# Value products of four chunks issued together at every fourth step, with six buffers of probabilities

## The chip, the cores and the metric

The kernel runs on one core of a Trainium2 chip. The metric is the device time of one execution in microseconds (us); the number given for a kernel is the median of several runs. Engines: PE (TensorE, matmuls), PEld (its weight loads, which overlap PE), DVE (VectorE), ACT (ScalarE), POOL (GpSimd), SP (SyncE, which issues the DMAs).

## The reference

One decoder layer on 16 sequences of 56 tokens with 128 features, all in float32, in three parts:

```
x = x + mamba2(layernorm(x))                       # two heads of 128, state 64, convolution of 4 taps
x = x + cross_attention(layernorm(x), context)     # 16 heads of 8; context 16 x 1500 x 128; mask
x = x + ffn(layernorm(x))                          # self-attention of 16 heads, then 8 experts, top 2
```

The change is in the second part. For each sequence (batch entry) it computes

```
scores = Q K^T / sqrt(8)           # 16 heads, 56 queries, 1500 keys
scores = where(mask == 0, -1e-9, scores)
att    = softmax(scores)
out    = att V                     # then the output projection
```

In the inputs that are run the mask is all ones.

## The kernel before

The cross-attention is one software pipeline over the 16 batch entries, called batches here. The 1500 keys of a batch are 12 chunks of 125 (`NC`, `CK`), and one chunk is one step: `iteration(i)` runs over steps s = 0 to 11. In the steps of batch i, PE also works for the next two batches. All 16 heads x 56 queries = 896 columns are handled at once.

What PE issues in a step, in this order (function `iteration` under `@block.tensor`, lines 562 to 588):

- `score_product(i, s)`: four matmuls, the transposed scores of chunk s into one of two PSUM double banks `st`. It waits until the exponential of chunk s - 2 has been done. At s = 0 it also waits for `row_done`, the row of negated maxima that ACT copies into `q_stack`.
- `max_product(i + 1, u)`: two of 21 units in most steps (three in step 0, the last in step 9, line 360), 128 x 500 scores each into one of two banks `mx`, whose only use is the maximum over keys. DVE reduces each (line 1008), and the unit after next waits for that.
- `key_product(i + 2, s)` in steps 0 to 2, into the single bank `ms`. ACT reads it (`key_high`, L1287), then DVE (`k_lo`, L896), and only then may the next one be written.
- `den_product(i - 1)` in step 3, into `ms`; DVE takes the reciprocal (L1050).
- `value_product(i + 1, s - 5)` in steps 5 to 7, eight matmuls into `ms`, which ACT copies out (`take_values`, L1293).
- `row_product`, part 0 at the end of step 9 and part 1 at the start of step 11, into `ms`; ACT copies each into `q_stack` (`take_row`, L1299), part 0 after exponential 9 and part 1 ahead of exponential 11.
- `pv_product(i, n)`, the value products of chunk n: eight pairs of heads, each one product of 125 x 32 by 125 x 112 that runs as two matmuls (16 in all), accumulated in bank `pv`. It reads the probabilities that ACT left in `p_sb[n % PB]`. In even steps from 2 on PE issues chunks s - 2 and s - 1 at the end of the step; chunks 10 and 11 go at the end of step 0 of the next iteration.

ACT computes the exponentials (`exponentials`, lines 1301 to 1305), one per step, of all 896 columns; the one of chunk s first waits until the value product of chunk s - PB has been done. After chunk 11's value product, DVE multiplies the bank `pv` by a mask (`u_mask`, L1045, at the end of its step 0), POOL folds it (`u_col`, L1569), and `den_product` of step 3 reads that. SP loads the context and stacks the keys of batches to come. In the last batch (i = 15), where no maxima, keys or values of later batches are left, PE issues parts of what follows the loop (`first_half_stage`, line 551): the output projection of half the tokens in step 1, then the input, the queries and keys and the values of the self-attention.

The order on each engine is written out by hand; engines are kept together by semaphores alone. Most matmuls are recorded at L427, the line of the helper `mm`, so groups of them are told apart by their tiles.

Of the kernel before, what the change touches and what calls it, by code (L numbers as in the profile page):

```python
# [25 lines left out]
B, S = 16, 56  # L26
# [6 lines left out]
NC = CTX // CK  # L33
# [21 lines left out]
NF = FI // 128  # L55
SCALE = float(DK) ** -0.5
LN_EXP = "natural_log_exp_and_others"
PB = 4


PAIRS = [(t, 2 * VH * (4 * r + t), 2 * S * (4 * r + t), r) for r in range(2) for t in range(4)]
# [66 lines left out]
def wait(eng, sem, value):  # L128

    if not isinstance(value, int) or value > 0:  # L130
        eng.wait_ge(sem, value)
# [7 lines left out]
def build(nc, x, ctx_t, mask_t, mask_rows, cst_d, mw_d, xw_d, fw_d, w13_d, conv_w, small, rows, out):  # L139
    es, context, early, query, cross, late = (ExitStack() for _ in range(6))  # L140
    with es:
        def sb(name, shape, dt=F32, where=es):
            return where.enter_context(nc.sbuf_tensor(name, shape, dt))
# [82 lines left out]
        query.close()  # L226
        p_sb = [sb(f"p{i}", [CK, HQ], where=cross) for i in range(PB)]
        kept_rows = sb("kept_rows", [128, NT, CTX], U8, cross)
# [81 lines left out]
        def bc(ap, shape, *at):  # L310

            for i in at:
                ap = ap.unsqueeze(i)
            return ap.broadcast_to(shape)
# [4 lines left out]
        def split(ap):  # L319

            return ap.rearrange("p (h n) -> p h n", h=2)
# [38 lines left out]
        def units_of_step(s):  # L360

            return range(3) if s == 0 else range(2 * s + 1, min(2 * s + 3, NU))
# [62 lines left out]
        def _(pe):  # L425
            def mm(o, lhs, rhs, start=True, stop=True):
                return pe.matmul(o, lhs, rhs, start=start, stop=stop, skip_group_check=True)  # L427


            def key_product(b, n):  # L430

                if n == 0:
                    wait(pe, ctx_in[b.parity], b.buffer_count(16))
                    if b.reg is None and b.k == 1:
                        wait(pe, v_done, NKB)
                    elif b.reg is not None or b.k > 1:
                        wait(pe, row_done, b.plus(-1).count(2))
                else:
                    wait(pe, k_lo_done, b.count(NKB, n))
                mm(ms[:, 0:KB], wk_t, ctx_sb[b.parity][:, n * KB:(n + 1) * KB]).then_inc(k_ps, 1)  # L440

            def value_product(b, n):

                if n == 0:
                    if b.reg is None and b.k == 0:
                        wait(pe, k_lo_done, NKB)
                    else:
                        wait(pe, k_lo_done, keys_read(b.plus(1)))
                        wait(pe, inv_done, b.plus(-1).count(1))
                else:  # L450
                    wait(pe, v_done, b.count(NKB, n))
                for c in range(4):
                    s = (4 * n + c) * CK
                    last = mm(ms[0:CK, c * D:(c + 1) * D], ctx_sb[b.parity][:, s:s + CK], wv_t)
                last.then_inc(v_ps, 1)

            def max_product(b, u):

                t, k = divmod(u, NKB)
                if u == 0:  # L460
                    wait(pe, q_blk_done, b.plus(1).count(1))
                    wait(pe, k_hi_done, b.plus(1).count(NKB))
                wait(pe, mx_read, b.count(NU, u - (2 if b.reg is None and b.k == 0 else 1)))
                mm(max_bank(b, u)[:, 0:KB], q_blk[b.parity][:, t * 128:(t + 1) * 128],
                   k_hi[b.parity][:, k * KB:(k + 1) * KB]).then_inc(mx_ps, 1)

            def row_product(b, n):

                wait(pe, neg_done, b.count(2, n + 1))
                if n == 1:  # L470
                    wait(pe, row_done, b.count(2, 1))
                elif b.reg is None and b.k == 0:
                    wait(pe, k_lo_done, 2 * NKB)
                else:
                    wait(pe, v_done, b.plus(1).count(NKB))
                ts = range(4) if n == 0 else range(4, NT)
                for t in ts:
                    last = mm(ms[0:1, (t - ts[0]) * 128:(t - ts[0] + 1) * 128], col(neg_max, t), ident_r[:, :])
                last.then_inc(row_ps, 1)

            def score_product(b, s):

                p = b.parity
                if s == 0:
                    wait(pe, stacked[p], b.buffer_count(16 * 3 * NG))
                    wait(pe, q_stack_done, b.plus(1).count(1))
                    wait(pe, row_done, b.plus(1).count(2))
                wait(pe, exp_done, b.count(NC, s - 1))
                for q in range(NG):
                    last = mm(st[s % 2][0:CK, q // 2, (q % 2) * GQ:(q % 2 + 1) * GQ],  # L490
                              k_stack[p][:, q, s * CK:(s + 1) * CK], q_stack[p][:, q * GQ:(q + 1) * GQ])
                last.then_inc(st_ps, 1)

            def pv_product(b, s):

                wait(pe, exp_done, b.count(NC, s + 1))
                if s == 0:
                    wait(pe, masked_done, b.count(1))
                    wait(pe, v_done, b.plus(1).count(NKB))
                for t, vc, qc, r in PAIRS:  # L500
                    last = mm(pv[32 * t:32 * t + 32, 2 * S * r:2 * S * (r + 1)], v_sb[b.parity][:, s, vc:vc + 32],
                              p_sb[s % PB][:, qc:qc + 2 * S], start=(s == 0 and r == 0), stop=(s == NC - 1))
                last.then_inc(pv_done, 1)

            def den_product(b):

                wait(pe, fold_done, b.plus(1).count(1))
                wait(pe, k_lo_done, keys_read(b.plus(3)))
                wait(pe, inv_done, b.count(1))
                mm(ms[:, 0:2 * S], spread, u_col[:, :, :].rearrange("p a q -> p (a q)")).then_inc(den_ps, 1)  # L510
# [40 lines left out]
            def first_half_stage(s):  # L551

                if s == 1:
                    output_product(0)
                if s == 7:
                    attention_input(0)
                if s == 9:
                    query_key_products(0)
                if s == 11:
                    self_value_products(0)  # L560

            def iteration(i):
                for s in range(NC):
                    units = units_of_step(s) if i.plus(1).within(B) else ()
                    if s == ROW_STEPS[1] and i.plus(1).within(B):
                        row_product(i.plus(1), 1)
                    if i.within(B):
                        score_product(i, s)
                    for u in units[:2]:
                        max_product(i.plus(1), u)  # L570
                    if s < NKB and i.plus(2).within(B):
                        key_product(i.plus(2), s)
                    for u in units[2:]:
                        max_product(i.plus(1), u)
                    if s == 3 and i.plus(-1).within(B):
                        den_product(i.plus(-1))
                    if 5 <= s < 5 + NKB and i.plus(1).within(B):
                        value_product(i.plus(1), s - 5)
                    if s == ROW_STEPS[0] and i.plus(1).within(B):
                        row_product(i.plus(1), 0)  # L580
                    if s == 0 and i.plus(-1).within(B):
                        for n in (NC - 2, NC - 1):
                            pv_product(i.plus(-1), n)
                    elif s > 0 and s % 2 == 0 and i.within(B):
                        for n in (s - 2, s - 1):
                            pv_product(i, n)
                    if i.reg is None and i.k == B - 1:
                        first_half_stage(s)
# [119 lines left out]
            row_product(b0, 1)  # L708

            pipeline(pe, iteration)  # L710


# [154 lines left out]
        def _(dv):  # L867
# [161 lines left out]
            def mask_probs(b, s):  # L1029
# [4 lines left out]
                if s == 0:  # L1034
                    dv.wait_ge(masked_prob_done, spreads)
                dv.copy_predicated(p_sb[s % PB][:, :].rearrange("p (h q) -> p h q", h=H),
                                   bc(key_masked[:, s, :], [CK, H, S], 1),
# [240 lines left out]
        def _(ac):  # L1278
# [22 lines left out]
            def exponentials(b, s, masked):  # L1301
                wait(ac, st_ps, b.count(NC, s + 1))
                wait(ac, pv_done, b.count(NC, s - PB + 1))
                ac.activation(split(p_sb[s % PB][:, :]), st[s % 2][0:CK, :, 0:HALF], ACT.Exp) \  # L1304
                    .then_inc(raw_exp if masked else exp_done, 1)
# [459 lines left out]
```

## Time and profile before

| | |
|---|---|
| median of 3 runs | 679.73 us (679.31 to 680.08) |
| the profiled execution | 683.72 us |
| its span in the trace | 681.9 us |
| mean granted clock of PE | 0.932 |
| the cross-attention loop | about 111 to 506 us of the span |

The profile has one page and several views of the trace. The page gives the busy time of each engine and the chain of work that ended last, which is followed back from the last instruction; a view by stretch gives busy times and PE's granted clock; a timeline gives merged instructions in order of time. Starts of matmuls are recorded and their ends modelled, so durations of successive rows overlap, and the distance of two starts says more than a duration.

### The profile page before, as it was taken

The numbers are of one execution on the slowest core, as the hardware profiler recorded it, in microseconds if no ns is written. First come the engines' busy times: TensorE is split into PE (matmuls) and PEld (weight loads), VectorE is DVE, ScalarE is ACT, GpSimd is POOL, SyncE is SP. The second block draws the span as 40 slices with busy tenths as digits, with TensorE's granted clock in tenths as the row PEclk, the third lists the DMA queues.
The fourth block names the chain that finished last, engine by engine and source line by source line (L and its number), as shares of the span: only waits on it lengthen the run. The fifth ranks groups of instructions, "written<-read, shape, count | busy, mean of one in ns | idle before, by whom it ended". The sixth has DMA issues, their size and how long they took to land.

```text
span 681.9 us, 16048 instructions
## 1 busy us (share of the span) xinstructions
PE 618.2 (91%) x6202; PEld 458.1 (67%) x6202; DVE 419.3 (61%) x873; ACT 342.2 (50%) x469; POOL 130.0 (19%) x106
## 2 busy tenths in 40 slices
PE   2999698999999999999999999999987889989997
PEld 1566444766766766776776776777766734579996
DVE  5760546676676676677677677666446513686564
ACT  1312252566666656656656656655663624425421
POOL 3400166022022022022022112101131512420000
PEclk9999785999999999999999999999995657979999
DMA  8061051165366367357347446526003000000001
GB/s 300 39 142 51 0 109 30 46 138 134 95 135 153 79 130 170 77 113 180 90 99 171 110 113 138 127 56 137 2 1 124 0 1 1 1 1 1 1 1 28
DMA packets 15325, 56.70 MB, mean 83 GB/s; under 512 B 4022, under 2 KB 6199, under 8 KB 15028
## 3 DMA queue, kind: packets, MB, share of 16 engines
q1 hardware_dynamic: 15284, 56.15, 34.2%
q8 instruction: 26, 0.43, 0.3%
q14 instruction: 15, 0.12, 0.1%
HBM read 18.81 MB, written 0.46 MB: 28 GB/s over the span
## 4 chain that ended last, share of the span: by engine, by line
PE 67%; DVE 14%; ACT 9%; issue 6%; DMA 2%; SPq 0%; POOL 0%; DVEq 0%; ACTq 0%; POOLq 0%
PE st L427 25%; PE mx L427 15%; PE ms L427 15%; PE pv L427 11%; DVE part_max L1008 5%; ACT p L1304 3%; ACT q_stack L1299 2%; DMA ctx<-in_ctx_t 2%; DVE inv L1050 1%; DVE k_lo L896 1%; DVE f_inv L1107 1%; ACT k_hi L1287 1%; DVE dt L939 1%; ACT L1510 0%; DVE xn L883 0%
## 5 line engine op out<-in xcount | busy, mean ns | idle before, releaser
L1008 DVE TENSOR_REDUCE part_max<-mx 128x1 f32<-128x500 f32 x329 | 208.5, 673 | 99.5 <-PE mx L427 94.2
L1304 ACT ACTIVATE p<-st 125x896 f32<-125x896 f32 x192 | 176.0, 918 | 97.6 <-PE st L427 92.9
L427 PE MATMUL st<-q_stack,k_stack 97*125 97x224 f32 x768 | 135.9, 299 | 6.1 <-ACT q_stack L1299 6.1
L427 PE MATMUL mx<-k_hi,q_blk 128*128 128x500 f32 x329 | 120.3, 427 | 5.3 <-DVE part_max L1008 2.0
L427 PEld LDWEIGHTS st<-q_stack,k_stack 97*125 97x125 f32 x768 | 100.8, 189 | 30.6 <-issue 30.1
L427 PE MATMUL pv<-p,v 125*32 125x112 f32 x3072 | 93.6, 262 | 0.0
L427 PEld LDWEIGHTS pv<-p,v 125*32 125x32 f32 x3072 | 70.3, 109 | 27.6 <-issue 22.7
L427 PEld LDWEIGHTS mx<-k_hi,q_blk 128*128 128x128 f32 x329 | 54.1, 193 | 27.4 <-DVE part_max L1008 25.7
L1569 POOL TENSOR_TENSOR u_col<-u_mask 128x112 f32<-128x112 f32 x16 | 7.5, 470 | 318.1 <-DVE u_mask L1045 317.3
L427 PE MATMUL ms<-ctx,xw 128*128 128x500 f32 x96 | 53.9, 645 | 12.8 <-DVE k_lo L896 8.0
L896 DVE SCALAR_TENSOR_TENSOR k_lo<-ms,xw,k_hi 128x500 fp32r<-128x500 f32 x48 | 35.3, 735 | 27.7 <-ACT k_hi L1287 27.7
L427 PEld LDWEIGHTS ms<-xw,ctx 128*125 128x125 f32 x384 | 48.1, 187 | 5.3 <-ACT v L1293 3.2
L427 PE MATMUL ms<-xw,ctx 128*125 128x128 f32 x384 | 50.5, 274 | 0.0
L1287 ACT ACTIVATE k_hi<-ms,xw 128x500 fp32r<-128x500 f32 x48 | 32.6, 678 | 34.1 <-PE ms L427 34.1
L1293 ACT COPY v<-ms 125x512 f32<-125x512 f32 x48 | 28.4, 591 | 39.5 <-PE ms L427 39.5
L427 PE MATMUL st<-fqb_hi,w_hi 128*128 128x448 f32 x128 | 41.6, 386 | 1.0 <-DVE h_t L1244 1.0
L1510 ACT ACTIVATE ffn_t<-st 128x448 f32<-128x448 f32 x32 | 17.3, 545 | 40.2 <-PE st L427 35.4
L427 PEld LDWEIGHTS ms<-ctx,xw 128*128 128x128 f32 x96 | 17.7, 202 | 23.5 <-DVE k_lo L896 19.6
L1244 DVE TENSOR_TENSOR h_t<-ffn_t,st 128x448 f32<-128x448 f32 x32 | 19.5, 619 | 18.7 <-ACT ffn_t L1510 18.7
L1551 POOL TENSOR_TENSOR q_blk<-q_all,cst 128x896 fp32r<-128x896 f32 x16 | 27.1, 1692 | 9.8 <-ACT q_all L1364 8.6
L427 PEld LDWEIGHTS st<-fqb_hi,w_hi 128*128 128x128 f32 x128 | 24.9, 195 | 3.8 <-DVE h_t L1244 1.7
L1559 POOL TENSOR_TENSOR q_stack<-q_parts,cst 96x896 fp32r<-96x896 f32 x16 | 26.8, 1677 | 3.2 <-POOL q_blk L1551 3.0
(208 smaller groups left out, 746.0 us busy)
## 6 DMA issues: line engine op xcount, KB each, us to landing
k_stack<-k_hi SPq DMA_DIRECT2D x128, 187.5 KB, 4.5
ctx<-in_ctx_t SPq DMA_DIRECT2D x16, 750.0 KB, 4.1
k_stack<-k_lo SPq DMA_DIRECT2D x64, 187.5 KB, 4.5
w<-in_w SPq DMA_DIRECT2D x1, 2048.0 KB, 8.1
fw<-in_fw SPq DMA_DIRECT2D x1, 1029.0 KB, 14.8
conv_sb<-in_conv_w SPq DMA_DIRECT2D x1, 768.0 KB
xw<-in_xw SPq DMA_DIRECT2D x1, 516.0 KB, 10.4
mw<-in_mw SPq DMA_DIRECT2D x1, 450.5 KB, 8.8
```

Source lines behind the costliest of these rows:

```text
L427: return pe.matmul(o, lhs, rhs, start=start, stop=stop, skip_group_check=True)
L896: dv.scalar_tensor_tensor(out=k_lo[b.parity][:, c], in0=ms[:, 0:KB], scalar=bk_col, in1=k_hi[b.parity][:, c].bitcast(F32), op0=ALU.add, op ...
L1008: dv.tensor_reduce(part, scores, AX, ALU.max).then_inc(mx_read, 1)
L1244: dv.tensor_tensor(h_t[m % 2][:, n, :], silu_a[g % 2], st[g % 2][:, 1, 0:HALF], ALU.mult) \
L1287: ac.activation(k_hi[b.parity][:, n * KB:(n + 1) * KB], ms[:, 0:KB], ACT.Identity, bias=bk_col) \
L1293: ac.copy(dst[:, :, :, 0:DK], ms[0:CK, :].rearrange("p (c h e) -> p c h e", c=4, e=DK)) \
L1299: ac.copy(q_stack[b.parity][3 * GR:STK, c], ms[0:1, 0:c.stop - c.start]).then_inc(row_done, 1)
L1304: ac.activation(split(p_sb[s % PB][:, :]), st[s % 2][0:CK, :, 0:HALF], ACT.Exp) \
L1510: ac.activation(silu_a[g % 2], st[g % 2][:, 0, 0:HALF], ACT.Silu).then_inc(sig["silu"], 1)
L1551: po.tensor_tensor(q_blk[b.parity][:, :].rearrange("p (h q) -> p h q", h=H), bc(q_all[:, bass.ds(b.count(S), S)].bitcast(F32), [D, H, S], ...
L1559: po.tensor_tensor(q_stack[b.parity][0:3 * GR, :].rearrange("p (g h q) -> p g h q", g=NG, h=GH), bc(q_parts[:, :, bass.ds(b.count(S), S)]. ...
L1569: po.tensor_tensor(u_col[:, :, :], u_mask[:, :, 0:S], u_mask[:, :, S:2 * S], ALU.add) \
```

## The change

The number of probability buffers goes from 4 to 6, and the value products are issued four chunks at a time, at the end of steps 4 and 8 and of step 0 of the next iteration, instead of two at a time at the end of steps 2, 4, 6, 8, 10 and 0. The exponential of chunk s then waits for the value product of chunk s - 6. Number and operands of all instructions stay the same.

```diff
-PB = 4
+PB = 6
+PG = 4
@@ iteration of the tensor engine
                     if s == 0 and i.plus(-1).within(B):
-                        for n in (NC - 2, NC - 1):
+                        for n in range(NC - PG, NC):
                             pv_product(i.plus(-1), n)
-                    elif s > 0 and s % 2 == 0 and i.within(B):
-                        for n in (s - 2, s - 1):
+                    elif s > 0 and s % PG == 0 and i.within(B):
+                        for n in range(s - PG, s):
                             pv_product(i, n)
```

## Rows read from the trace of the kernel before

**Rows 1.** The page: busy time with its share of the span, and the chain by engine.

```profile
PE 618.2 (91%) x6202; PEld 458.1 (67%) x6202; DVE 419.3 (61%) x873; ACT 342.2 (50%) x469; POOL 130.0 (19%) x106
...
PE 67%; DVE 14%; ACT 9%; issue 6%; DMA 2%; SPq 0%; POOL 0%; DVEq 0%; ACTq 0%; POOLq 0%
```

**Rows 2.** Busy time by stretch; in the end PE's granted clock, DMA share, GB/s.

```profile
core 0: us, PE busy (x) PEld busy (x) DVE busy (x) ACT busy (x) POOL busy (x), PEclk, DMA share, GB/s
101.00:104.00 3.00, 2.47 (x6) 0.94 (x6) 3.00 (x7) 0.20 (x1) 2.92 (x3) 1.00 1.01 212
104.00:107.00 3.00, 1.92 (x7) 1.13 (x8) 2.96 (x6) 0.00 (x0) 2.94 (x2) 0.52 0.22 42
...
105.00:130.00 25.00, 21.36 (x165) 14.56 (x169) 16.97 (x31) 10.31 (x14) 8.57 (x4) 0.74 0.01 3
305.00:330.00 25.00, 23.77 (x302) 17.86 (x301) 17.18 (x31) 15.66 (x21) 3.75 (x3) 1.00 0.53 123
```

**Rows 3.** Timeline of PE over one batch: start, duration, instructions, [idle before, releaser].

```profile
309.81 0.97 PE L427 MATMUL pv<-p,v 125*32 125x112 f32 x32
...
311.93 0.69 PE L427 MATMUL st<-q_stack,k_stack 97*125 97x224 f32 x4 [0.40 <-ACT q_stack L1299]
...
314.09 0.97 PE L427 MATMUL pv<-p,v 125*32 125x112 f32 x32
314.99 0.70 PE L427 MATMUL st<-q_stack,k_stack 97*125 97x224 f32 x4
...
318.54 1.10 PE L427 MATMUL ms<-ctx,xw 128*128 128x500 f32 x2 [0.65 <-DVE k_lo L896]
...
324.62 0.99 PE L427 MATMUL mx<-k_hi,q_blk 128*128 128x500 f32 x2
325.46 1.03 PE L427 MATMUL ms<-xw,ctx 128*125 128x128 f32 x8
...
327.25 1.06 PE L427 MATMUL ms<-xw,ctx 128*125 128x128 f32 x8
328.24 0.97 PE L427 MATMUL pv<-p,v 125*32 125x112 f32 x32
...
329.68 0.63 PE L427 MATMUL mx<-k_hi,q_blk 128*128 128x500 f32 x2
330.15 1.03 PE L427 MATMUL ms<-xw,ctx 128*125 128x128 f32 x8
330.94 0.68 PE L427 MATMUL st<-q_stack,k_stack 97*125 97x224 f32 x4
...
332.91 0.70 PE L427 MATMUL st<-q_stack,k_stack 97*125 97x224 f32 x4
...
336.73 0.69 PE L427 MATMUL st<-q_stack,k_stack 97*125 97x224 f32 x4 [0.30 <-ACT q_stack L1299]
```

**Rows 4.** Timeline of DVE in steps 2 and 3 of the same batch.

```profile
317.74 0.74 DVE L896 SCALAR_TENSOR_TENSOR k_lo<-ms,xw,k_hi 128x500 fp32r<-128x500 f32 x1 [0.52 <-ACT k_hi L1287]
318.40 1.25 DVE L1008 TENSOR_REDUCE part_max<-mx 128x1 f32<-128x500 f32 x2
320.39 0.74 DVE L896 SCALAR_TENSOR_TENSOR k_lo<-ms,xw,k_hi 128x500 fp32r<-128x500 f32 x1 [0.74 <-ACT k_hi L1287]
321.44 1.27 DVE L1008 TENSOR_REDUCE part_max<-mx 128x1 f32<-128x500 f32 x2 [0.31 <-PE mx L427]
```

**Rows 5.** Timeline of ACT in steps 9 to 11: the two row copies.

```profile
309.69 0.57 ACT L1299 CAST q_stack<-ms 1x512 fp32r<-1x512 f32 x1
310.29 0.92 ACT L1304 ACTIVATE p<-st 125x896 f32<-125x896 f32 x1
311.23 0.47 ACT L1299 CAST q_stack<-ms 1x384 fp32r<-1x384 f32 x1
```

**Rows 6.** Narrow timelines of PE inside one group of 32 value matmuls.

```profile
303.47 0.47 PE L427 MATMUL pv<-p,v 125*32 125x112 f32 x12
...
303.85 0.47 PE L427 MATMUL pv<-p,v 125*32 125x112 f32 x12
304.25 0.37 PE L427 MATMUL st<-q_stack,k_stack 97*125 97x224 f32 x1
```

**Rows 7.** Timeline of PE at the end of the loop.

```profile
504.82 0.97 PE L427 MATMUL pv<-p,v 125*32 125x112 f32 x32
```

## The prediction

> **What bounds the kernel now.** The page comes first: PE is busy for 91% of the span, DVE for 61%, and PE holds 67% of the chain that ended last, DVE 14%, ACT 9% [rows 1]. That invites the reading "PE is the bound", so the question is where the other third of the chain lies. The table by stretch comes next: in the cross-attention loop the granted clock is 1.00 and PE is busy 23.77 of 25.00 us [rows 2], so each batch has some idle time. The timeline of PE shows where. I call the score products of chunk s "st s", the maximum products mx, the products in `ms` key 0 to 2 (steps 0 to 2) and v0 to v2 (steps 5 to 7), and all value products of one step a group. One batch runs from st 0 at 311.93 to st 0 at 336.73 [rows 3], 24.80 us. Three parts of it matter:
>
> - Steps 0 to 3: PE waits 0.65 us before key 2 (318.54) for `k_lo` [rows 3]. Each key product waits for ACT's and then DVE's read of the one before, so what delays key 1 delays key 2, and with it the `k_lo` at 320.39 on DVE [rows 4].
> - Steps 5 to 7: v0, v1 and v2 share one bank, which ACT must empty each time. v0 (325.46) to v1 (327.25) is 1.79 us. v1 to v2 (330.15) is 2.90, since a group stands between them, at 328.24 [rows 3].
> - Steps 9 to the next 0: ACT sets the pace. It does exponential 9, a row copy (309.69), exponential 10, a row copy (311.23), and st 0 at 311.93 waits for that last copy after 0.40 us of idling [rows 3, 5]. The group at 309.81 lies inside this stretch, so it costs nothing there.
>
> **What a group costs.** Two chunks are 32 matmuls, eight waves of four. In the group that st follows at 304.25, the second wave starts at 303.47 and the sixth at 303.85 [rows 6]: 0.38 for four waves, 0.095 for one. The eighth then starts at 304.04, and leaving the group takes 0.21. From its first wave to the next st a group takes 0.90 (314.09 to 314.99 [rows 3]). Four chunks in one have eight more waves and still one exit: 0.90 + 8 x 0.095 = 1.66, which is 0.76 more. The trace has no group of 64, so the bounds are 1.59 (one wave time of the exit hidden) and 1.80 (no gain over two groups); I take 1.66, as chunk follows chunk inside today's groups at the same pace.
>
> Three of six groups a batch disappear. Each merger saves an exit, 2 x 0.90 - 1.66 = 0.14. Entering after a key or v product costs 0.20 (v1 to the group 0.99, v2 at 330.15 to st at 330.94 0.79 [rows 3]), and two such entries go. So PE's own work falls by 3 x 0.14 + 2 x 0.20 = 0.82 us a batch. It is worth what the chain takes of it.
>
> **Step by step through a middle batch**, as shift against the same instruction of before:
>
> 1. Step 0. The group holds chunks 8 to 11 instead of 10 and 11. Exponential 11 is ready, as before. What stands behind it on PE, st 1, an mx pair and key 1, comes 0.76 late; nothing takes this up, because PE runs without a gap from 311.93 to there. `u_mask` on DVE waits for the longer group too, but its maxima of step 1 are as late. Key 1's delay goes through both reads to key 2: 0.76 late.
> 2. Steps 2 and 3. The group of step 2 is gone, so PE reaches the maxima of step 3 earlier than before. DVE takes over as the late one: its `k_lo` of 320.39 is 0.76 late, and the maxima of step 3 are queued behind it. DVE idled 0.31 us before them (321.44), and successive instructions of DVE overlap by 0.08 in their modelled ends (317.74 with 0.74, then 318.40) [rows 4]: 0.76 - 0.31 - 0.08 = 0.37 late. These reads free the banks for mx of step 4: 0.37 late.
> 3. Step 4. Its group, now chunks 0 to 3, starts 0.37 late and lasts 0.76 longer: st 5 is 1.13 late. Before, the mx pair behind st 5 took 0.84 to v0 (324.62 to 325.46), as its second waited for DVE's reads; a free pair takes 0.47 (329.68 to 330.15) [rows 3]. DVE's reads are only 0.37 late, so this wait is gone, and v0 is 1.13 - 0.37 = 0.76 late.
> 4. Step 6. No group. v1 to v2 falls from 2.90 to the 1.79 of v0 to v1, not lower, since ACT's exponential and copy lie between two uses of the bank. That is 1.11 back: v2 is 0.35 early.
> 5. Step 8. The group, chunks 4 to 7, lasts 0.76 longer: st 9 is 0.41 late.
> 6. Step 10. No group. PE idles where it stood; ACT's chain from st 9 (332.91) to the next st 0 (336.73) stays 3.82 [rows 3]. Nothing comes back: the next st 0 is 0.41 late.
>
> So PE does 0.82 us less and the batch takes 0.41 us longer: products are moved out of a stretch in which ACT's chain hid them (step 10) and one in which DVE's did (step 2), into steps in which they delay others.
>
> The buffers. With six, exponential s waits for value product s - 6. At step 10 that is chunk 4, issued in step 8; at step 3 of the next batch it is chunk 9, issued in step 0: always finished. No wait is added, and SP's and POOL's queues keep their order (POOL's fold is 0.76 later, two steps ahead of its use). Price zero; if one bound, an exponential would idle behind a group, at most 0.76.
>
> **The sum.** Batches 1 to 13 have all six items: 13 x 0.41 = +5.3. Batch 0 has no group in step 0, so items 2 and 3 leave v0 about 0.3 late and the rest makes -0.1. Batch 14 issues no key products, so its first delay is mostly absorbed: -0.1. In batch 15 the group of step 0 stands ahead of the output product and the normalization that hangs on it (+0.76, most of it kept), and the last group of the loop, at 504.82 [rows 7], has four chunks: I take +1.2 for the end of the loop, bounds +0.7 and +1.6. Sum: 5.3 - 0.2 + 1.2 = +6.3 us.
>
> The profiled execution took 683.72 us (its span 681.9) and would take 690.0. The median of the runs shown is 679.73, 4.0 lower, and the forecast for it is 686.0. Bounds for a middle batch: -0.35, if step 0's delay were absorbed whole, and +0.8, if item 4 gave back only 0.7.
>
> **A loss by the clock.** From 101 on PE ran maximum products that waited for DVE; from 104 to 107 its mean granted clock is 0.52, and 0.74 over 105 to 130 [rows 2]: 2.4 GHz fell to 1.2 and stayed for 25 x 0.26 / 0.5 = 13 us. The loop of before never fell after that. The changed one gives PE two gaps of about 1 us between st 10 and the next st 0. If the clock fell there once, for as long as it did then, PE would lose up to 6.5 us. Gaps of 0.65 and 0.40 in every batch of before, at 1.00, speak against it. The Trainium skill, "TensorE: Matmul & The Clock Gate", section "A second HAM failure mode: psum-queue depth-cycling", says that small idle gaps between groups of matmuls can make the clock oscillate. The loop of before, with such gaps, does not show it. After the loop PE often runs at half clock, and a loop that ends 6 us later may shift these stretches: I allow 3 us both ways.
>
> **Rivals.**
> - PE is the bound after all: the 0.82 us counts in 15.5 batches, -12.7, 667.0. For it: 91% busy and 67% of the chain. Against it: idle time before st 0 and key 2. 8%.
> - Step 0's delay is absorbed. Place: from key 1 to `k_lo`. It decides whether DVE is the late one there anyway. Then 13 x -0.35 + 1.0 = -3.5, 676.2. Against it: PE waited 0.65 us for just this chain. 8%.
> - Item 4 gives back less, or an exponential waits in spite of six buffers (the edit not doing what it says): 13 x 0.8 + 1.0 = +11.4, 691.1. 8%.
> - The clock falls once inside the loop: 686.0 + 6.5 = 692.5. 6%.
>
> **Numbers.** My forecast has 70%, with its own range 683 to 689; 2% of it lies within 0.2% (1.4 us, about what a measurement of this kernel can tell from no change), and 1% of the absorbed case. Faster: 8 + 7 = 15%. Same: 3%. Slower: 68 + 8 + 6 = 82%. The range 681.5 to 690 leaves out both faster cases and most of the last two.
>
> **What would show it.** The period of the loop is 25.2 to 25.3 us, not 24.8 to 24.9, at granted clock 1.00, with PE busy about 1 us less of 25; 64 matmuls take 1.66 to the next st; v1 to v2 takes 1.79; v0 comes 0.76 later after st 0 than before; st 0 still waits for `q_stack`, and PE idles after st 10. I am wrong if the period is below 24.8 (then step 0's delay does not count), above 25.5, if v1 to v2 stays above 2, or if the clock leaves 1.00 between 130 and 510 us.

## The result: 2% slower, in the direction of the forecast and past its range

The changed kernel's four runs gave 689.69, 692.40, 697.58 and 698.66 us, median 694.99; four runs of before gave a median of 679.90. The ratio is 1.0199, 95% interval 1.0155 to 1.0244, that is 10.5 to 16.6 us more. The forecast was 686.0, range 681.5 to 690. The profiled execution is the slowest of the four: 698.66 us, span 696.9. I call this kernel "changed". All spans below are of single profiled executions.

The page of the changed kernel, busy time and the chain by engine, to be read against [rows 1]:

```profile
PE 612.5 (88%) x6202; PEld 461.8 (66%) x6202; DVE 419.7 (60%) x873; ACT 338.6 (49%) x469; POOL 130.0 (19%) x106
...
PE 73%; DVE 10%; ACT 9%; issue 4%; DMA 2%; SPq 0%; POOL 0%; ACTq 0%; DVEq 0%; POOLq 0%
```

PE works less (612.5 against 618.2 us) and its share of the chain grows (73% against 67%). That fits products that left places where another engine was the late one and went to places where PE is; the timelines below show the places.

The timeline of PE over one batch of the changed kernel, from the group of step 8 to v2, to be read against [rows 3]:

```profile
311.16 1.74 PE L428 MATMUL pv<-p,v 125*32 125x112 f32 x64
312.83 0.69 PE L428 MATMUL st<-q_stack,k_stack 97*125 97x224 f32 x4
...
314.07 0.65 PE L428 MATMUL st<-q_stack,k_stack 97*125 97x224 f32 x4
315.52 0.34 PE L428 MATMUL ms<-ident_r,neg_max 128*1 128x128 f32 x3 [0.80 <-DVE neg_max L1027]
...
316.75 0.69 PE L428 MATMUL st<-q_stack,k_stack 97*125 97x224 f32 x4 [0.41 <-ACT q_stack L1300]
...
318.89 1.74 PE L428 MATMUL pv<-p,v 125*32 125x112 f32 x64
320.56 0.69 PE L428 MATMUL st<-q_stack,k_stack 97*125 97x224 f32 x4
...
324.10 1.11 PE L428 MATMUL ms<-ctx,xw 128*128 128x500 f32 x2 [0.65 <-DVE k_lo L897]
...
326.75 0.47 PE L428 MATMUL ms<-u_col,cst 128*128 128x112 f32 x2 [0.65 <-DVE k_lo L897]
...
331.01 1.03 PE L428 MATMUL ms<-xw,ctx 128*125 128x128 f32 x8
...
332.78 1.09 PE L428 MATMUL ms<-xw,ctx 128*125 128x128 f32 x8
...
334.60 1.09 PE L428 MATMUL ms<-xw,ctx 128*125 128x128 f32 x8
```

Counted from st 0 (316.75; 311.93 before): key 2 is at 7.35 (6.61 before), v0 at 14.26 (13.53), and v1 to v2 is 1.82 (2.90). A group of 64 takes 1.67 to the next st. After st 10 (314.07) PE now waits 0.80 us for `neg_max`, where the group at 309.81 stood, and there is a new wait of 0.65 for `k_lo` ahead of the denominator product of step 3.

The distance of two second row copies is the period of a batch. In ACT's timeline of the changed kernel:

```profile
188.07 0.47 ACT L1300 CAST q_stack<-ms 1x384 fp32r<-1x384 f32 x1
...
213.31 0.47 ACT L1300 CAST q_stack<-ms 1x384 fp32r<-1x384 f32 x1
...
240.24 0.47 ACT L1300 CAST q_stack<-ms 1x384 fp32r<-1x384 f32 x1
```

The first period is 25.24, as forecast; the second is 26.93. The table by stretch (columns as in [rows 2]) shows what differs; its second row is the stretch in which the long batch begins, its third belongs to batch 14:

```profile
180.00:205.00 25.00, 22.56 (x301) 17.44 (x300) 16.94 (x32) 15.09 (x21) 3.76 (x3) 1.00 0.53 123
205.00:230.00 25.00, 22.45 (x288) 16.66 (x287) 15.49 (x28) 13.81 (x19) 3.75 (x3) 0.93 0.53 123
...
455.00:480.00 25.00, 23.21 (x293) 18.72 (x293) 14.73 (x28) 12.64 (x17) 2.06 (x2) 0.86 0.43 91
```

PE's mean granted clock is 0.93 in the second stretch: for part of it the engine ran at 1.2 instead of 2.4 GHz. I call this a fall of the clock. It happened in two of batches 1 to 13, the middle batches (periods 26.93 and 26.94), and again in batch 14 (0.86). Each middle fall cost 1.65 us against the mean of the other periods, 25.28.

The 15.0 us between the two spans (681.9 and 696.9) are therefore: +0.7 before the loop and -0.6 in batch 0 (the forecast had nothing and -0.1; a second profile of the changed kernel has -0.2 and -0.2); 13 x 0.44 = +5.7 in batches 1 to 13 without falls; +3.3 for the two falls in them; +2.6 in batch 14 (25.51 against 22.87); +0.5 at the end of the loop; +2.7 behind the loop, where the code is the same. The last is the clock too. From the reciprocal of the last batch to the end, one row each of before, the changed kernel, and the same changed kernel profiled once more:

```profile
508.09:681.90 173.81, 156.64 (x1072) 122.04 (x1071) 96.67 (x234) 64.74 (x104) 33.55 (x33) 0.81 0.05 16
```

```profile
520.39:696.90 176.51, 159.29 (x1072) 124.27 (x1071) 97.75 (x234) 64.76 (x104) 33.55 (x33) 0.79 0.05 15
```

```profile
518.22:688.00 169.78, 152.65 (x1072) 119.57 (x1071) 96.86 (x234) 64.76 (x104) 33.56 (x33) 0.84 0.05 16
```

With the same 1072 matmuls the stretch takes 169.8 to 176.5 us at a mean clock of 0.84 to 0.79, and both ends of that range come from one and the same kernel. A single run's time thus carries up to 6.7 us that the order in the loop does not decide. Periods from the traces don't carry it, so the experiments are judged by periods, and by times only where the intervals allow it.

### The profile page after: what moved, and what is told of

Same layout as the page of the kernel before. It is cut to its first block, busy times and chain, and to the rows that moved or that the text cites. A ratio compares the mean times of both kernels' runs of the same rounds, so it can differ in the third digit from the quotient of the medians.

```text
span 696.9 us, 16064 instructions
## 1 busy us (share of the span) xinstructions
PE 612.5 (88%) x6202; PEld 461.8 (66%) x6202; DVE 419.7 (60%) x873; ACT 338.6 (49%) x469; POOL 130.0 (19%) x106
## 4 chain that ended last, share of the span: by engine, by line
PE 73%; DVE 10%; ACT 9%; issue 4%; DMA 2%; SPq 0%; POOL 0%; ACTq 0%; DVEq 0%; POOLq 0%
PE st L428 25%; PE mx L428 17%; PE ms L428 16%; PE pv L428 14%; DVE k_lo L897 3%; ACT k_hi L1288 3%; ACT p L1305 2%; DVE part_max L1009 2%; ACT q_stack L1300 2%; DMA ctx<-in_ctx_t 2%; DVE f_inv L1108 1%; DVE stats L874 0%; ACT L1511 0%; DVE xn L884 0%; DVE h_t L1245 0%
## 5 line engine op out<-in xcount | busy, mean ns | idle before, releaser
L428 PE MATMUL st<-q_stack,k_stack 97*125 97x224 f32 x768 | 139.1, 304 | 7.2 <-ACT q_stack L1300 6.2
L428 PE MATMUL mx<-k_hi,q_blk 128*128 128x500 f32 x329 | 117.3, 424 | 3.8 <-DVE part_max L1009 2.6
L428 PE MATMUL pv<-p,v 125*32 125x112 f32 x3072 | 85.7, 265 | 0.0
L428 PEld LDWEIGHTS pv<-p,v 125*32 125x32 f32 x3072 | 73.9, 112 | 14.7 <-issue 14.3
```

## Experiments

All kernels below but one have six buffers. A list like 4: 0-3 means that chunks 0 to 3 are issued at the end of step 4; those at 0 belong to the batch before. Before is 0: 10-11, 2: 0-1, 4: 2-3, 6: 4-5, 8: 6-7, 10: 8-9. The changed kernel is 0: 8-11, 4: 0-3, 8: 4-7.

**Buffers alone.** Is it the layout, or the looser wait?

```diff
-PB = 4
+PB = 6
```

> Six buffers alone, groups of two chunks as before. Both theories: the loop period stays 24.80 to 24.90 us, PE's clock stays at 1.00 in the loop, 679.7 within 1.4 us. If the layout of the buffers or the looser wait mattered, the period would differ by more than 0.05.

Measured: 681.32 us median, ratio 0.9999 (0.9968 to 1.0031); periods 24.79 and 24.89 in turn, clock 1.00 in the loop. The buffers cost and give nothing by themselves.

**The changed kernel again**, without an edit.

> The changed kernel once more, to see how often PE's clock falls inside the loop. My theory (order 0.43 us a batch, falls on top): each run is 686 to 690 plus about 1.65 us for each short fall; runs spread over 688 to 699, and in any profile the periods without a fall are 25.2 to 25.35. Rival (the spread comes from the stretch before or after the loop): the loop takes the same time in every profile and falls do not move.

Measured: six runs, 689.82 to 699.92, median 693.14, ratio 1.0191 (1.0136 to 1.0245). Its profile (span 688.0) has periods of 25.23 to 25.35 and one fall, in another batch than before (26.83), and batch 14 again took 25.44. So the order costs the same in both profiles. The middle falls move; the one in batch 14 came both times.

**Step 0's group back to two, step 10's group restored.** 0: 10-11, 4: 0-3, 8: 4-7, 10: 8-9. The edit is shown against the kernel before, and `PB = 6` goes with it. Most that follow have the same edit with other numbers; kernels that place chunks inside a step have a second one.

```diff
+GROUPS = {0: (10, 11), 4: (0, 1, 2, 3), 8: (4, 5, 6, 7), 10: (8, 9)}
...
-                        for n in (NC - 2, NC - 1):
+                        for n in GROUPS[0]:
...
-                    elif s > 0 and s % 2 == 0 and i.within(B):
-                        for n in (s - 2, s - 1):
+                    elif s > 0 and i.within(B):
+                        for n in GROUPS.get(s, ()):
```

> Groups: chunks 10, 11 in step 0; 0 to 3 in step 4; 4 to 7 in step 8; 8, 9 in step 10. So against the changed kernel only the step-0 group is cut to two and step 10 has its group again. My theory: step 0's delay of 0.76 goes; st 5 is 0.3 late, v1 to v2 gives back 1.11, step 8 costs 0.76, so the period is 24.75 to 24.85, the clock stays at 1.00 in the loop, 679 to 680.5. Rival (long groups cost by themselves, wherever they stand): two of three long groups remain, so the period is 25.0 to 25.2 and the time 683 to 685.

Measured: periods 24.49 and 24.58, ratio 0.9933 (0.9909 to 0.9957), 677.10 us, clock 1.00 in all middle batches. The mean is 24.54. Against the changed kernel (25.28 without its falls) that is 0.74 us a batch less, the forecast's price of step 0's delay. Against before (24.84) it is 0.30 less, and my expectation (24.75 to 24.85) missed that: I had carried over the +0.3 of batch 0, which has no divide in step 3. The forecast's own item 2 gives it: with no step-2 group and no delay, DVE's 0.31 of idling goes and v0 is as early as before, so 0.76 - 1.11 = -0.35 remains. PE's timeline of this kernel shows who is late in step 3:

```profile
318.12 0.47 PE L428 MATMUL ms<-u_col,cst 128*128 128x112 f32 x2 [0.64 <-DVE k_lo L897]
...
319.71 1.74 PE L428 MATMUL pv<-p,v 125*32 125x112 f32 x64
321.38 0.70 PE L428 MATMUL st<-q_stack,k_stack 97*125 97x224 f32 x4
```

Long groups are not slow by themselves: with two of them the kernel beats before.

**Four chunks in step 10.** 0: 10-11, 4: 0-3, 8: 4-5, 10: 6-9.

> Groups: chunks 10, 11 in step 0; 0 to 3 in step 4; 4, 5 in step 8; 6 to 9 in step 10. My theory: step 8 costs 0.76 less than in the kernel of before's order with four chunks there, and the long group in step 10 delays row product 1 by 0.4 to 0.7 beyond the maxima, of which ACT's chain shows up to 0.3: period 24.0 to 24.4, 667 to 673. Rival (a long group costs the same anywhere): period 24.8 or more, 680 or more.

Measured: periods 24.37 and 24.47, ratio 0.9926 (0.9893 to 0.9960), 674.70 us. That is at the upper end of the periods expected, and 0.12 below the previous kernel: if step 8 gives its 0.76 back, 0.64 of it is lost in step 10. Row product 1 stands behind the group, and the slack that it has on ACT is 0.15 (exponential 10 ends at 311.21, the product's last row at 311.06 in the trace of before). ACT's second row copy now waits 0.67 us for that product in every batch.

**Step 0's long group alone.** 0: 8-11, 2: 0-1, 4: 2-3, 6: 4-5, 8: 6-7, none in step 10.

> Six buffers, groups of two in steps 2, 4, 6 and 8, chunks 8 to 11 in step 0, none in step 10. Walk along the chain: step 0 makes key 2 late by 0.76, DVE's 0.31 of idling in step 3 remains since step 2 has its group, nothing comes back: period 25.5 to 25.7, 690 to 693 without falls. Rival (the step-0 delay is absorbed): 24.85 to 25.0. Theory A of the clock gives falls on top, in the profile or in the spread of runs; theory B gives them here as well, unlike in the run with the cut chunks.

Measured: periods 25.55 and 25.65, 0.75 above before: the delay arrives in full, the rival that it is absorbed falls. 693.83 us, ratio 1.0200 (1.0129 to 1.0270). PE again waits 0.81 us for `neg_max` in each batch of this kernel, yet its thirteen middle batches ran at 1.00 in this profile; the clock fell in batches 14 and 15.

**Filler in the gap.** The changed kernel with 0.9 us of matmuls after st 10. They restart the accumulation of the value bank, so sums over earlier chunks are lost.

```diff
                             pv_product(i, n)
+                    if s == 10 and i.within(B):
+                        for n in range(4):
+                            mm(pv[:, 448:512], ones[:, :], ident[:, 0:64])
```

> The changed kernel with four extra matmuls of 128x128 by 64 columns at the end of step 10, into columns of the value bank that nothing reads: about 0.9 us of work in the gap between st 10 and row product 1. My theory (the gap makes the clock fall): no fall inside the loop, period unchanged at 25.2 to 25.35, 687 to 690. Rival (falls come from the length of the groups or from the smaller work of the whole batch): falls as before, in the profile at least one stretch of the loop below 1.00, median 692 to 697.

Measured: 689.12 us (four runs, 686.16 to 694.79), ratio 1.0140 (1.0071 to 1.0209). PE's timeline, and two rows of its table by stretch:

```profile
312.00 1.01 PE L428 MATMUL pv<-cst,ones 128*128 128x64 f32 x8
312.97 0.34 PE L428 MATMUL ms<-ident_r,neg_max 128*1 128x128 f32 x3
```

```profile
205.00:230.00 25.00, 23.24 (x307) 18.18 (x307) 16.88 (x31) 15.12 (x20) 3.75 (x3) 1.00 0.53 123
455.00:480.00 25.00, 23.70 (x322) 19.66 (x321) 17.20 (x33) 15.30 (x20) 2.06 (x2) 1.00 0.44 94
```

The wait for `neg_max` is filled, the periods stay at 25.24 to 25.38, and the clock is 1.00 through all middle batches and batch 14, which takes 22.77 instead of 25.51. There is more work, and batches 1 to 14 together are 5.8 us shorter than in the first profile of the changed kernel and 4.2 shorter than in the second. With the falls out, the order costs a middle batch 0.46 (25.30 against 24.84). This is one profile: thirteen middle batches without a fall would not say much alone, since the changed kernel had one or two in thirteen, but batch 14 fell in both of its profiles and did not here. (One of its runs was 694.79; without a trace it can't be told whether it fell in the loop or behind it.)

**The gap without the order, first try.** The kernel before (four buffers), with chunks 8 and 9 of step 10 cut to their first pair of heads.

```diff
-                for t, vc, qc, r in PAIRS:
+                for t, vc, qc, r in PAIRS[:1] if s in (8, 9) else PAIRS:
```

> The kernel before, with most of the value products of chunks 8 and 9 (step 10) left out: only the first pair of heads of each is computed. That makes the gap of the changed kernel and changes nothing else. My theory: the period stays 24.8 to 24.9 because ACT sets the pace there, and PE's clock falls now and then in the loop, for 1.5 to 2 us each: 680 to 689. Rival (the gap has nothing to do with the falls): clock 1.00 throughout and 679 to 680.5. Second rival (the group in step 10 was on the chain after all): the period falls by up to 0.8.

Measured: periods 24.79 and 24.88, 680.80 us, ratio 1.0002 (0.9970 to 1.0034), clock 1.00. The group of step 10 is worth nothing in time, as the forecast had it (item 6). No falls, so my theory of the clock was in trouble; but PE's timeline shows that the cut group still fills much of the gap. The wait is 0.31, not 0.80:

```profile
309.37 0.57 PE L427 MATMUL pv<-p,v 125*32 125x112 f32 x4
310.25 0.34 PE L427 MATMUL ms<-ident_r,neg_max 128*1 128x128 f32 x3 [0.31 <-DVE neg_max L1026]
```

**The gap without the order, second try.** The same cut, but the two short products go to step 0 and step 10 is empty: 0: 8-11, 2: 0-1, 4: 2-3, 6: 4-5, 8: 6-7.

> The kernel before with six buffers and no group in step 10; chunks 8 and 9 stand in step 0 and only the first pair of heads of each is computed. The gap between st 10 and the next st 0 is then as empty as in the changed kernel, while step 0 costs some 0.1 us more. Theory A (that gap alone lets the clock fall): falls inside the loop in some runs, 680.5 plus 1.65 for each. Theory B (it takes the gap and the late step 0 together): clock 1.00 in the loop, 680 to 683, same spread as before. Period 24.9 to 25.0 in both.

Measured: 694.39 us, ratio 1.0191 (1.0144 to 1.0237). Periods 25.18 to 25.34, and 26.88, 26.74 and 26.78 in three batches. PE's timeline around the first of these and its table by stretch:

```profile
263.15 0.34 PE L428 MATMUL ms<-ident_r,neg_max 128*1 128x128 f32 x3 [0.82 <-DVE neg_max L1027]
...
264.38 0.93 PE L428 MATMUL st<-q_stack,k_stack 97*125 97x224 f32 x4 [0.41 <-ACT q_stack L1300]
...
265.97 1.87 PE L428 MATMUL ms<-ctx,xw 128*128 128x500 f32 x2
```

```profile
230.00:255.00 25.00, 23.03 (x273) 17.25 (x272) 17.09 (x32) 15.34 (x21) 3.75 (x3) 1.00 0.53 123
255.00:280.00 25.00, 22.94 (x259) 16.55 (x259) 16.00 (x28) 14.45 (x19) 3.75 (x3) 0.93 0.52 123
```

The wait is 0.82 us again, and right behind the gap, in the st 0 that follows 0.41 of idling, matmuls slow down: key 0 takes 1.87 instead of 1.00. All three falls of this profile, and all five in the two profiles of the changed kernel, begin within 1 us after the start of such an st 0. Steps 2 to 8 are as before here and no group is long, so the falls don't need the long groups. (The period is 0.38 above before, not 0.1 as I had put it: the four matmuls of the two cut chunks take 0.37, and step 0's group takes 1.27 to the next st instead of 0.90.)

Counted over all fourteen profiles: four have the gap of 0.80 to 0.82 (the changed kernel twice, step 0's long group alone, and this one), and 6 of their 52 middle batches fell. Of the 130 middle batches of the other ten, with no gap there or one of 0.31, none fell. Those four also have the longer group in step 0; only the filler keeps that group and takes the gap away.

**Products where PE waits.** In step 2 ahead of key 2 and in step 3 ahead of the denominator product PE waits 0.65 us for `k_lo`. Here chunks 0 and 1 go there one by one, and the rest is 0: 10-11, 4: 2-3, 8: 4-7, 10: 8-9.

```diff
+EARLY = {2: (0,), 3: (1,)}
...
+                    if i.within(B):
+                        for n in EARLY.get(s, ()):
+                            pv_product(i, n)
                     if s < NKB and i.plus(2).within(B):
                         key_product(i.plus(2), s)
```

> Products put where PE waits: chunk 0 in step 2 ahead of key 2, chunk 1 in step 3 ahead of the denominator product, chunks 2, 3 in step 4, 4 to 7 in step 8, 8, 9 in step 10, 10, 11 in step 0. My theory: both single chunks are free (0.65 us of waiting each time), DVE's 0.31 of idling goes, v1 to v2 gives 1.11 back and step 8 costs 0.76: 24.85 - 0.39 - 1.11 + 0.76 = 24.1, 668 to 671. Rival (single chunks cost an entry and an exit each on the chain, 0.5 to 0.6): period 24.6 or more.

Measured: periods 24.11 and 24.21 (forecast 24.1), 671.43 us, ratio 0.9865 (0.9811 to 0.9919). PE's timeline:

```profile
311.77 0.59 PE L429 MATMUL pv<-p,v 125*32 125x112 f32 x16
312.49 1.11 PE L429 MATMUL ms<-ctx,xw 128*128 128x500 f32 x2
...
314.42 0.59 PE L429 MATMUL pv<-p,v 125*32 125x112 f32 x16
315.14 0.47 PE L429 MATMUL ms<-u_col,cst 128*128 128x112 f32 x2
```

PE no longer waits for `k_lo` ahead of the key product and the denominator product: chunks 0 and 1 fill the two waits, and the period that was forecast for free chunks came.

**Two more moves at once.** As the last, with 8: 4-6, 10: 7-9, 11: 10, 0: 11.

> As the previous one, but chunks 4 to 6 in step 8, 7 to 9 in step 10, 10 at the end of step 11 and 11 alone in step 0. My theory: step 8 costs 0.38 less and row product 1 comes up to 0.2 late; step 0 costs 0.38 less and st 0 comes up to 0.2 late: period 23.6 to 23.9, 661 to 667. Rival (what is moved behind st 10 and st 11 is on ACT's chain): period 24.1 or more.

Measured: periods 23.95 and 24.24, mean of the thirteen middle batches 24.05, 670.06 us, ratio 0.9855 (0.9793 to 0.9918): 0.10 below the last (24.15), where I had expected 0.3 to 0.5. ACT's timeline shows one loss:

```profile
328.40 0.47 ACT L1304 CAST q_stack<-ms 1x384 fp32r<-1x384 f32 x1 [0.28 <-PE ms L429]
```

ACT now waits 0.28 us for row product 1, and before it waited for nothing there.

**Each of the two moves alone.** First 8: 4-6, 10: 7-9 with 0: 10-11:

> The filled order (single chunks in steps 2 and 3) with 4 to 6 in step 8 and 7 to 9 in step 10; step 0 keeps 10 and 11. One of the two moves of the run that gained too little. Theory: step 8 gives 0.38, row product 1 holds ACT's row copy up by 0.28 as seen there: period 24.0 to 24.1, 668 to 671. Rival (this move is what spoiled it): above 24.16.

Measured: periods 23.97 and 24.05, mean 24.01, 669.44 us, ratio 0.9819 (0.9769 to 0.9869). By the forecast's price step 8 gives 0.38; 0.24 of it is lost again, and ACT waits 0.27 to 0.28 us for row product 1 in every batch, as above. Then 11: 10, 0: 11 with 8: 4-7, 10: 8-9:

> The filled order with 4 to 7 in step 8, 8 and 9 in step 10, 10 at the end of step 11 and 11 alone in step 0: the other move. Theory: a group of one behind st 11 takes 0.78 to the next st where 0.53 to 0.6 were free, step 0 gives 0.38: period 23.9 to 24.1. Rival (this move is what spoiled it): above 24.16.

Measured: periods 23.98 and 24.26, mean 24.07, 676.11 us, ratio 0.9899 (0.9842 to 0.9957). Here 0.30 of step 0's 0.38 is used up. The single chunk behind st 11 stands ahead of st 0, which comes 0.52 us after it in one batch and 0.82 in the next; what the 0.82 waits for the profile does not show. Both moves keep little: 0.14 and 0.08 alone, 0.10 together. The times of these two differ by 6.7 us although their periods differ by 0.07 (0.9 us over the loop): from the last reciprocal to the end the profiles have 170.3 and 176.4 us, the clock's spread behind the loop once more.

The periods end ahead of batch 15, and that batch hides something. In four kernels that keep a group in step 10 (three chunks there, both moves at once, step 10's group restored, one chunk behind st 11) the clock fell once in batch 15, after another wait of PE, 0.79 us in one and 1.34 to 1.35 in three, for `ffn` on DVE. In the kernel with three chunks in step 10, PE's timeline and a row of its table by stretch:

```profile
484.68 0.60 PE L532 MATMUL mx<-cst,ffn 112*128 112x112 f32 x4 [1.34 <-DVE ffn L1146]
```

```profile
483.00:489.00 6.00, 4.66 (x64) 4.03 (x63) 1.02 (x2) 3.55 (x6) 0.00 (x0) 0.72 0.00 0
```

From the last row copy to the last reciprocal it takes 27.14 us, and the kernel with only the two early chunks, which has the same wait of 1.34 but no fall, 25.57. So step 10 is not the only place where a gap is followed by a fall, and a gap is not followed by one each time.

## Why the forecast was right and where it was wrong

- **A group of 64 takes 1.66.** Measured 1.67. The pace inside a group of 32 carried over.
- **Items 1 to 6.** Key 2 is 0.74 late (forecast 0.76), v0 0.73 (0.76), v1 to v2 is 1.82 (1.79), st 9 to the next st 0 is 3.92 (3.82; before has both, in turn). The periods without a fall are 25.24 and 25.33, 0.44 above before (0.41). The runs confirm the parts: step 0's delay 0.75 (alone) and 0.74 (taken away), step 10's group worth nothing (cut down, no change). PE's own work fell about as said: it is busy for 23.67 us of a batch before (311.93 to 336.73) and for 22.80 of one of the changed kernel (316.75 to 341.99). "PE is the bound" and "the delay is absorbed" both fall, and so does "item 4 gives back less".
- **The buffers.** Free, as said.
- **Batch 14.** The forecast of -0.1 holds where the clock does (22.77 against 22.87, with filler). In the changed kernel it was +2.6, all by the clock.
- **The end of the loop.** Mis-sized: +1.2 forecast. In the profile of the changed kernel it was +0.45, from the last row copy to the last reciprocal (25.39 against 24.94). Counted from the row copy, the last group starts 0.32 earlier than before and is 0.76 longer, which makes 0.44. I had allowed most of another 0.76 for the longer group of step 0. Whether the output product hid it, or the groups that are gone from steps 2, 6 and 10 outweighed it, no run shows apart.
- **The clock.** This step failed. The sum had no term for a fall inside the loop: I gave it 6%, and named as evidence against it that before has gaps of 0.65 and 0.40 in every batch at 1.00. The gaps that the change makes are larger together: 0.80, then row product and st, then 0.41, then st 0. They were in the forecast ("two gaps of about 1 us"), and I judged them by the smaller ones of before. The runs with and without the gap show that to have been wrong: 6 of 52 middle batches fell with it, three of them in the second gap kernel with short groups; none of 130 without it, neither with filler nor where the gap was 0.31. The price per fall was too high (6.5; measured 1.65 in a middle batch) and their number too low: two in the middle batches and a longer one in batch 14, 3.3 + 2.6 = 5.9 us together in the profiled execution.
- **Behind the loop.** I had allowed 3 us both ways; the fourteen profiles show 169.8 to 176.5, before 173.8, so the size was about right. It adds to what the falls cost: the four runs of the changed kernel lie up to 9 us apart.

In short, the sum of the chain, +6.3, was what the order costs (13 x 0.44 = 5.7, and 0.5 at the end). That the two agree to 0.1 is luck: the middle batches cost 0.4 more than forecast and the end of the loop 0.7 less. What the first profile has above it is the clock's, but for 0.2 ahead of batch 1. The three fastest runs are 689.7, 689.8 and 689.8, and the one of them that has a trace is no run without falls: it has one in a middle batch, +1.6, and one in batch 14, +2.6, and 678.5 to 679.3, the fastest of before, plus 6.2 and 4.2 makes 688.9 to 689.7. The medians, 693.1 and 695.0, lie higher; that this too is falls and the stretch behind the loop is likely, but not shown run by run. Step 10's group was worth nothing in time, and yet in the middle batches the clock fell only where it was gone and nothing filled the gap. The Trainium skill, "TensorE: Matmul & The Clock Gate", section "A second HAM failure mode: psum-queue depth-cycling", says that frequent small idle times between groups of matmuls can make the clock oscillate. The changed kernel's 0.93 and 0.86 agree, while before, with smaller gaps, did not show it.

Open: which batches fall, and whether the gap does it without the longer step 0 that came with it in each of these kernels. The kernel with step 0's long group alone has the same gap and its thirteen middle batches stayed at 1.00 in the one profile taken. Nor do single profiles tell how many falls an average run has; the spread of the runs (689.7 to 699.9) is made of these and of the stretch behind the loop, and I can't separate them in runs without a trace.

## What to carry to other kernels

Before work is grouped to save switches, ask for each place which engine is late there: by the profile some 0.8 to 0.9 us of PE work a batch was saved here, and the batch took 0.44 longer. Work that fits a stretch in which the engine waits anyway is free, even in small pieces: two single chunks in front of two waits of 0.65 us, and three chunks where two stood in step 10, made the kernel 1.8% faster (669.44 us, ratio 0.9819) with the same instructions. And an emptied gap on PE can cost clock, which the time of the gap alone does not show. Compare kernels by the period in the trace, and look at the clock before a difference of up to 6.7 us between single runs is put down to the code.

## What the runs showed of the hardware

Extra matmuls went with a faster loop: with 0.9 us of useless work in each gap, batches 1 to 14 took 5.8 and 4.2 us less than in the two profiles of the changed kernel, and the clock stayed at 1.00. Over all profiles 6 of 52 middle batches with a wait of 0.80 to 0.82 us for `neg_max` and one of 0.31 to 0.48 ahead of st 0 had a fall, and none of 130 in which that first wait was absent or 0.31. And the same code at the same place in the program took 169.8, 173.8 or 176.5 us, at a mean granted clock of 0.84, 0.81 and 0.79.
